# Last edge pass of a four-layer graph network: turned edge rows, one own product, paired one-hots, spread additions

## The edit

The edge attributes come in a second layout, already turned, so an edge tile is loaded with features on the partitions: 128 strided pieces of 512 bytes in place of one stretch. TensorE's transpose of it and ScalarE's copy go away. The own gate and core parts of a block stand side by side and are multiplied in one product of 256 columns. The local numbers are written twice side by side, once, so that the one-hot compares pairs of 16-bit numbers. The four additions into the sums are spread between the other VectorE work. The widening copy of the one-hot moves to the end of ScalarE's step. The gathered rows are waited for only at VectorE's addition, and their GpSimd program is `feed`, which copies the indices of ten batches at a time, where `gathers` copied those of one. For unsorted edges a new function turns the rows first; here its body is skipped.

```diff
-        def feed(pool, tag, table, order, place, got, freed):
+        def feed(pool, tag, table, order, place, got, freed, ring=ARING):
                     for r in range(ARING):
-                        if not (opening and half == 0):
-                            pool.wait_ge(freed, (turn - 1) * ARING + r + 1)
+                        slot = (half * ARING + r) % ring
+                        if not (opening and half * ARING + r < ring):
+                            pool.wait_ge(freed, turn * ARING + r - ring + 1)
...
-                        gathers(pool, tag + "o", [from_table], joined)
+                    feed(pool, tag, table, by_dst, ring, got, joined, RING)
...
-                            sp.wait_ge(joined, s - (RING - 1))
+                            sp.wait_ge(projected, s - (RING - 1))
...
-                            sp.dma_start(ering[:, r, k, :], edge_rows[bass.ds(first[k], P), :]
+                            sp.dma_start(ering[:, r, k, :], edge_t[:, bass.ds(first[k], P)]
                                          ).then_inc(edge_got[r], 16)
...
+                dve.tensor_copy(lo_pairs, by_dst["lo"][:, :].unsqueeze(2).to_broadcast([P, TILES, 2]))
...
# VectorE, one step
+                            dve.scalar_tensor_tensor(gate[r], ...).then_inc(split, 1)
                         merge(0)
-                        merge(1, 2)
+                            dve.scalar_tensor_tensor(core[r], ...).then_inc(cored, 1)
+                        merge(1)
+                            dve.tensor_tensor(in_pairs(hot_bf[r]), lanes(lane_bf), numbers(s), ALU.is_equal
+                                              ).then_inc(hot_ready, 1)
+                        merge(2)
                             dve.tensor_tensor(core[r], core[r], gate[r], ALU.mult).then_inc(sent, 1)
                         merge(3)
-                            dve.tensor_tensor(hot_bf[r], lanes(lane_bf), numbers(s), ALU.is_equal)
+                            arrived(dve, got, s - 2, (r4 - 2) % RING, 16 * U)
                             dve.tensor_tensor(both[r], zp[r][:], ring[:, (r4 - 2) % RING, :, :], ALU.add)
...
# TensorE
-                                pe.matmul(tp[0][:, k, :], hot_bf[r][:, k, :], ident_bf[:], start=True, stop=True)
-                                last = pe.transpose(tp[1][:, k, :], ering[:, r4, k, :], ident[:])
+                                last = pe.matmul(tp[r][:, k, :], hot_bf[r][:, k, :], ident_bf[:],
+                                                 start=True, stop=True)
...
-                                pe.matmul(zp[c][:, k, :], edge_t[c][:, k, :], weights["edge"][:, :],
+                                pe.matmul(zp[c][:, k, :], ering[:, (r4 - 1) % RING, k, :], weights["edge"][:, :],
                                           start=True, stop=False)
-                                for half, own in ((0, own_gate), (D, own_core)):
-                                    last = pe.matmul(
-                                        zp[c][:, k, half:half + D], hot_t[c][:, k, :],
-                                        own[:, bass.ds(block_of[k], 1), :].rearrange("p b f -> p (b f)"),
-                                        start=False, stop=(half > 0))
+                                last = pe.matmul(
+                                    zp[c][:, k, :], hot_t[c][:, k, :],
+                                    own_both[:, bass.ds(block_of[k], 1), :].rearrange("p b f -> p (b f)"),
+                                    start=False, stop=True)
...
# ScalarE
-                            act.activation(hot[r4], hot_bf[r], ACT.Copy)
                             act.wait_ge(turned, s + 1)
-                            act.activation(hot_t[r], tp[0][:], ACT.Copy)
-                            act.activation(edge_t[r], tp[1][:], ACT.Copy).then_inc(copied, 1)
+                            act.activation(hot_t[r], tp[r][:], ACT.Copy).then_inc(copied, 1)
...
+                        if within(s, BATCHES):
+                            act.activation(hot[r4], hot_bf[r], ACT.Copy).then_inc(widened, 1)
```

More of the change, by code:

```diff
@@ L160, in gnn @@
         slab_acc = sb("slab_acc", [P, SLAB])
-        slab_a = sb("slab_a", [P, SLAB])
-        slab_b = sb("slab_b", [P, SLAB])
+        slab_ab = sb("slab_ab", [P, 2 * SLAB])
+        slab_a, slab_b = slab_ab[:, 0:SLAB], slab_ab[:, SLAB:2 * SLAB]
         rings = sb("rings", [P, RING * U * 3 * D])
@@ L201, in gnn @@
         pairs = dram("pairs", [ROWS + 1, 2 * P], I32)
+        sorted_edge_t = dram("sorted_edge_t", [D, TILES * P])
         tab0 = dram("tab0", [NB * P, W_ATT])
@@ L1317, in turns @@
                             pool.indirect_dma_start(
-                                out=place[:, r, k, :], out_offset=None, in_=table,
+                                out=place[:, slot, k, :], out_offset=None, in_=table,
                                 in_offset=bass.IndirectOffsetOnAxis(
                                     ap=stage_idx[:, half * ARING + r, k:k + 1], axis=0)
-                            ).then_inc(got[r], 16)
+                            ).then_inc(got[slot], 16)
             pairs_of_turns = order["count"] // (ARING * TURNS)
@@ L1994, in _, with sort_edges, step @@
                     ordered_only(sp, body)
-        def gated(tag, table, edge_rows, own_gate, own_core, sums):
+        def sort_edges(tag, edge_rows, table_t):
+            turned, copied = sem(f"{tag}_turned"), sem(f"{tag}_copied")
+            stored = [sem(f"{tag}_stored{r}") for r in range(2)]
+            ring = rows[:, 0:RING * U * D].rearrange("p (r k f) -> p r k f", r=RING, k=U)
+            out_t = [rows2[:, r * U * P:(r + 1) * U * P] for r in range(2)]
+            with ExitStack() as local, nc.Block() as block:
+                tp = [local.enter_context(nc.psum_tensor(f"{tag}_t{r}", [P, U, P], F32)) for r in range(2)]
+                got = [sem(f"{tag}_got{r}") for r in range(RING)]
+                @block.gpsimd
+                def _(pool):
+                    ordered = is_in_order(pool)
+                    with pool.If(ordered == 0):
+                        gathers(pool, tag, [(edge_rows, by_dst["edge"], stage_edge, ring, got)], turned)
+                @block.tensor
+                def _(pe):
+                    def step(s, r):
+                        arrived(pe, got, s, r, 16 * U)
+                        if past(s, 2):
+                            pe.wait_ge(copied, s - 1)
+                        for k in range(U):
+                            last = pe.transpose(tp[r % 2][:, k, :], ring[:, r, k, :], ident[:])
+                        last.then_inc(turned, 1)
+                    ordered = is_in_order(pe)
+                    with pe.If(ordered == 0):
+                        steps(pe, BATCHES, RING, 0, step)
+                @block.vector
+                def _(dve):
+                    def step(s, r):
+                        dve.wait_ge(turned, s + 1)
+                        if past(s, 2):
+                            dve.wait_ge(stored[r], (s - r) * 8)
+                        dve.tensor_copy(out_t[r], tp[r].rearrange("p k e -> p (k e)")).then_inc(copied, 1)
+                    ordered = is_in_order(dve)
+                    with dve.If(ordered == 0):
+                        steps(dve, BATCHES, 2, 0, step)
+                @block.sync
+                def _(sp):
+                    def step(s, r):
+                        sp.wait_ge(copied, s + 1)
+                        sp.dma_start(table_t[:, bass.ds(s * (U * P), U * P)], out_t[r]).then_inc(stored[r], 16)
+                    ordered = is_in_order(sp)
+                    with sp.If(ordered == 0):
+                        steps(sp, BATCHES, 2, 0, step)
+                        for r in range(2):
+                            sp.wait_ge(stored[r], 8 * BATCHES)
@@ L1998, in gated @@
+        def gated(tag, table, edge_t, sorted_t, own_both, sums):
             hot_ready, turned, copied, joined = (sem(f"{tag}_{n}") for n in ("hot", "turned", "copied", "joined"))
@@ L2001, in gated @@
             mixed, merged, cleared, chain = (sem(f"{tag}_{n}") for n in ("mixed", "merged", "cleared", "chain"))
+            widened, cored = sem(f"{tag}_widened"), sem(f"{tag}_cored")
             ring = rows[:, :].rearrange("p (r k f) -> p r k f", r=RING, k=U)
@@ L2004, in gated @@
             home = slab_h
-            lanes = lambda a: a[:].unsqueeze(1).to_broadcast([P, U, P])
+            in_pairs = lambda a: a.rearrange("p k (l e) -> p k l e", e=2)
+            lanes = lambda a: a[:, :].rearrange("p (l e) -> p l e", e=2).unsqueeze(1).to_broadcast([P, U, P // 2, 2])
+            lo_pairs = late[:, TILES:2 * TILES].bitcast(BF16).rearrange("p (t e) -> p t e", e=2)
             pos = [0]
@@ L2017, in gated @@
             hot_t = [tiles4(work(512)) for _ in range(2)]
-            edge_t = [tiles4(work(512)) for _ in range(2)]
             soft = [tiles4(work(1024)) for _ in range(2)]
@@ L2048, in step, with sorted_step @@
                         for k in range(U):
```

(58 more changed lines are left out.)

## The computation

```python
def _L3_gnn_ref(x, edge_index, edge_attr, W_f, b_f, W_s, b_s):
    src, dst = edge_index[0], edge_index[1]
    z = jnp.concatenate([x[dst], x[src], edge_attr], axis=-1)
    gate = jax.nn.sigmoid(z @ W_f + b_f)
    core = jax.nn.softplus(z @ W_s + b_s)
    msg = gate * core
    agg = jax.ops.segment_sum(msg, dst, num_segments=x.shape[0])
    return x + agg
```

## Where the time went without the edit

| what | us |
|---|---|
| median of 3 runs | 6248.3 (6248.07 to 6255.58) |
| profiled execution, its own time | 6244.44 |
| its span | 6241.4 |
| PE / PEld busy | 4684.1 / 3765.7 |
| DVE busy | 3888.5 |
| ACT busy | 2901.7 |
| POOL busy | 3083.4 |

### One profiled run, no edit

One profiled execution on the slowest core, in us unless ns is written; L12 is line 12 of the kernel. 1 busy time (PEld: TensorE's weight loads), 2 busy tenths in 40 slices (PEclk: granted clock), 3 DMA queues, 4 the chain that ended last, 5 costly groups with the idle time before them and its releaser, 6 DMA issues. The chain is left out here.

```text
span 6241.4 us, 131196 instructions
## 1 busy us (share of the span) xinstructions
PE 4684.1 (75%) x34493; PEld 3765.7 (60%) x34494; DVE 3888.5 (62%) x12908; ACT 2901.7 (46%) x6046; POOL 3083.4 (49%) x3290
## 2 busy tenths in 40 slices
PE   0003777777772787777739999999998599999997
PEld 0002677777762777777725665445444488888886
DVE  8884666666657776777777777100000588888887
ACT  4001444444441444444426666000000499999997
POOL 3660777777764677777700000000000178888885
PEclk9998999999995899999969999999999799999998
DMA  1001222222242122222202333556555244444444
GB/s 36 1 2 44 53 54 54 54 54 54 54 44 52 44 53 53 53 53 53 53 5 114 143 143 152 203 191 207 199 191 171 80 143 140 139 139 140 138 138 118
DMA packets 347635, 594.93 MB, mean 95 GB/s; under 512 B 76767, under 2 KB 222128, under 8 KB 347216
## 3 DMA queue, kind: packets, MB, share of 16 engines
q1 hardware_dynamic: 237024, 348.44, 16.5%
q0 software_dynamic: 110192, 242.20, 16.0%
HBM read 483.72 MB, written 107.48 MB: 95 GB/s over the span
## 5 line engine op out<-in xcount | busy, mean ns | idle before, releaser
L1317 POOL DMA_INDIRECT rings<-tab,stage_idx x1840 | 1787.9, 972 | 583.2 <-issue 559.3
L1288 POOL DMA_INDIRECT rings<-tab,stage_idx x880 | 912.7, 1037 | 238.5 <-issue 199.8
L1278 POOL COPY stage_idx<-dst_idx 128x4 int32 (+1 forms) x220 | 87.8, 399 | 1793.9 <-POOLq L2188 1792.6
L1616 ACT ACTIVATE slab_b<-a_x 128x512 f32<-128x512 f32 x460 | 274.7, 597 | 1356.5 <-PE a_x L1584 1342.3
L1582 PE MATMUL a_x<-quarter,rings 128*128 128x128 f32 x3680 | 858.5, 317 | 0.0
L1523 DVE SCALAR_TENSOR_TENSOR slab_acc<-slab_acc,slab_b,a_o 128x129 f32 x1840 | 637.9, 347 | 346.9 <-PE a_o L1602 263.2
L1581 PE MATMUL a_x<-far_bf,slab_b 128*128 128x128 bf16 x1840 | 417.3, 227 | 546.8 <-DVE slab_b L1509 287.7
L1584 PE MATMUL a_x<-own,quarter 128*128 x3680 | 754.1, 289 | 0.0
L1892 PE MATMUL bs_a<-rings,slab_h 128*128 128x512 bf16 (+1 forms) x1911 | 701.5, 369 | 12.5 <-DMA rings<-adjacency 12.5
L1892 PE MATMUL bs_a<-rings,slab_b 128*128 128x512 bf16 (+1 forms) x1911 | 701.9, 369 | 0.0
L1892 PE MATMUL bs_a<-rings,slab_a 128*128 128x512 bf16 (+1 forms) x1911 | 701.7, 369 | 0.0
(11 more groups left out here) (426 smaller groups left out, 9740.8 us busy)
## 6 DMA issues: line engine op xcount, KB each, us to landing
rings<-adjacency SPq DMA_DIRECT2D x338, 512.0 KB
adjacency<-rings SPq DMA_DIRECT2D x169, 512.0 KB, 2.6
rings<-in_edge SPq DMA_DIRECT2D x880, 64.0 KB
rings<-tab,stage_idx POOLq DMA_INDIRECT x2720
tab<-rings SPq DMA_DIRECT2D x52, 131.0 KB, 2.2
tab<-rings SPq DMA_DIRECT2D x26, 256.0 KB, 2.1
grouped<-slab_acc POOLq DMA_INDIRECT x245, 2.1
out<-slab_x SPq DMA_DIRECT2D x1, 3072.0 KB
```

What stands on the lines that cost most here:

```text
L1288: pool.indirect_dma_start(out=place[:, before, k, :], out_offset=None, in_=table, in_offset=bass.IndirectOffsetOnAxis(ap=stage[:, before, ...
L1317: pool.indirect_dma_start(out=place[:, r, k, :], out_offset=None, in_=table, in_offset=bass.IndirectOffsetOnAxis(ap=stage_idx[:, half * AR ...
```

## A guess before measuring

The prediction took GpSimd's gathers to bound the last pass, at 5.27 us a batch after the change. From 6248 us it took 79 us off and added 5 us for the skipped stage: 6174 us, range 6130 to 6215 us.

## On the chip

Run time went down by 1.1%.

The changed kernel takes 6183.13 us (6182.56 to 6186.65, 4 runs), against 6251.24 us for the kernel before on the same chip (4 runs): a ratio of 0.9893 (95% interval 0.988 to 0.9907), 68.1 us less. The span of the profiled execution went from 6241.4 to 6180.9 us.

What follows compares the result with a forecast made beforehand.

Steps and rivals of the forecast that it cites:

- the gathers bound the pass: Last pass: GpSimd's gathers set the period; ScalarE, VectorE and TensorE then each need about 4.5 to 5.0 us a batch.
- index copies once in ten batches free GpSimd: Last pass, GpSimd: index copy, 0.40 us of the 5.63 us period, comes once in ten batches, as in the attention passes.
- The gain in the pass: Last pass: the period falls from 5.63 to 5.27 us a batch, 79 us less over 220 batches.
- the upper of the two bounds: Last pass: four gathers at this pass's slower 1.037 us with gaps of 0.30 us make 5.35 us a batch.
- the other engines' relief stays off the path: Last pass: ScalarE loses a 0.59 us copy, VectorE's one-hot falls from 0.69 to perhaps 0.4 us; the gathers bound.
- spreading the four additions takes out VectorE's waits between them: Last pass, VectorE: with the additions spread, its waits between them go; no separate size given.
- a full clock stays: Last pass, TensorE: it keeps its main load, so some 90% busy and a full clock should stay.
- The way to 6340 us by a clock of 0.91: Last pass: TensorE, relieved of transposes, gets clock 0.91 instead of 1.00, adding 166 us; any slower outcome had chance 0.04.
- The cost of about 5 us for the skipped sorting stage at its barrier: At the skipped sorting stage's barrier: some 5 us of the gain is given back.

## Review

### Why the prediction was nearly right, and what it missed

The main cause of the measured outcome: GpSimd's four row gathers and its index copy fill the whole period of the last pass, before and after, and the change shortened that GpSimd work by 0.30 us a batch: the index copies fell by 0.38 us, the gaps ahead of the gathers grew by 0.13 us, and the gathers themselves lost 0.05 us. From the start of the first gather to the end of the last the pass went from 1239.2 to 1184.4 us, 54.8 us less, although the first gather took 6.7 us longer; without that it is 61.5 us. These are GpSimd's groups before the change, in the window from 5400 to 5800 us:

```profile
L1288 POOL DMA_INDIRECT rings<-tab,stage_idx x284 | 293.5, 1033 | 76.5 <-issue 62.8 <-DVE slab_h L2103 13.7
L1278 POOL COPY stage_idx<-dst_idx 128x4 int32 x71 | 31.2, 439 | 0.4
```

This table adds up GpSimd per batch, from the same window of each kernel:

| kernel | gathers, 4 x (mean + gap), us | index copies, us | sum | period | ratio of time |
|---|---|---|---|---|---|
| before | 4 x (1.033 + 0.269) = 5.21 | 0.44 | 5.65 | 5.63 | 1 |
| index copies once in ten batches, rest as before | 4 x (1.049 + 0.301) = 5.40 | 0.03 | 5.43 | 5.42 | 0.9936 |
| all of the change but the index copies | 4 x (1.025 + 0.270) = 5.18 | 0.36 | 5.54 | 5.52 | 0.9964 |
| changed, unpaired one-hot | 4 x (1.097 + 0.301) = 5.59 | 0.04 | 5.63 | 5.61 | 0.999 |
| changed | 4 x (1.021 + 0.302) = 5.29 | 0.06 | 5.35 | 5.33 | 0.9893 |
| changed, two VectorE instructions reading PSUM | 4 x (0.957 + 0.301) = 5.03 | 0.03 | 5.06 | 5.05 | 0.9793 |

Sum and period agree within 0.02 us in every row. They must, since a gap is all idle time ahead of a gather. What shows that GpSimd sets the period is the length of the gaps: in all six kernels each is 0.30 to 0.32 us behind a gather and 0.16 us behind an index copy, whichever engine it is put down to. Where one gather in four was taken away, 52 of the gaps were 0.8 to 1.3 us long.

Point by point:

- That the gathers bound the pass: right. With three gathers a batch in place of four the kernel took 0.973 of the time before, with a period of 4.90 us.
- That index copies once in ten batches free GpSimd: right, and the larger part. Alone they brought 0.64 of the 1.07%. The copies were 0.40 to 0.44 us a batch, of which 0.13 came back because the gap ahead of the first gather of a batch is 0.16 us behind a copy and 0.30 otherwise; that part the prediction had.
- The gain in the pass, forecast as 0.36 us x 220 = 79 us: measured 0.30 us a batch in the window, and 61.5 us over the whole pass. This is the term that was mis-sized. The sum took 5.27 us a batch, the middle between the attention passes' gather (972 ns) and this pass's own (1,037 ns); a gather measured 1,021 ns, so the upper of the two bounds, 5.35 us, was nearly the answer (5.33).
- That the other engines' relief stays off the path, so that it enters the sum only as slack: this step was wrong in its reason. The shorter one-hot on VectorE was booked as slack; undoing it alone in the changed kernel took the ratio from 0.9893 to 0.999, about 60 us. VectorE was not on the path in the sense of a wait, since it idled 62.6 of 400 us for gathered rows in that kernel. It set the length of the gathers: a gather that starts inside a VectorE instruction with both tiles in SBUF ends some 0.82 us after that instruction, where an undisturbed one takes 0.95 us. Shortening such an instruction from 685 to 415 ns shortens what a gather can lose. Counted as time beyond 0.948 us, the gathers lost 0.34 us a batch before, 0.29 after, 0.60 with the unpaired one-hot, and 0.03 with two VectorE instructions reading PSUM.
- That spreading the four additions takes out VectorE's waits between them: right, 43.3 us of 400 before and none after. Not foreseen was what the new order does to the gathers. Call a gather met when an instruction of VectorE with both tiles in SBUF is running at its start, and held when it ends later for it. VectorE's instructions with both tiles in SBUF now start up to 0.80 us apart. A held gather ends 0.82 us after such an instruction and the next gather starts 0.30 us later, often inside the next but one of these instructions. So 46% of the met gathers followed directly on another met one, where 1% did before; with the one-hot shortened such a second one found 0.26 us of the instruction left, with the unpaired one-hot 0.46 us.
- That a full clock stays: right, 0.99 to 1.00 up to 6000 us. The way to 6340 us by a clock of 0.91 did not come about.
- The cost of about 5 us for the skipped sorting stage at its barrier: mis-sized. From the end of VectorE's last addition of the stage ahead to GpSimd's first copy of the pass it took 1.26 us before and 1.68 us after, 0.42 us more. Not foreseen was that the first gather took 7.91 us, where it took 1.19 us before:

```profile
4955.18 1.19 POOL L1288 DMA_INDIRECT rings<-tab,stage_idx  x1 [0.76 <-POOL stage_idx L1278]
...
4960.06 7.91 POOL L1319 DMA_INDIRECT rings<-tab,stage_idx  x1 [0.91 <-POOL stage_idx L1304]
```

  The four kernels that have the skipped stage and the new index copies all show 7.91 us here; with the indices copied batch by batch the first two copies took 8.02 us together, where they took 0.33 us before. With the new index copies alone in the kernel before, the first gather took 1.19 us. So it is not the index copies; what it is stays open.
- A term that the sum did not have: the end of the pass. From the end of the last gather to the end of the kernel it was 47.0 us before and 36.5 us after, 10.5 us less. It was 47.6 us with the new index copies alone in the kernel before, and 36.4 to 36.5 us in the changed kernel with the indices copied batch by batch, with the unpaired one-hot, and with the two operands in PSUM. With three gathers a batch, where GpSimd waits for the others, it was 47.0 us. That fits the later wait for gathered rows: before, TensorE waited for them two steps ahead of VectorE's addition, and two periods are 10.7 us. No run changed that wait alone.

Together, 61.5 - 6.7 - 0.4 + 10.5 = 64.9 us. The two profiled spans differ by 60.5 us (the medians by 68.1; executions of the kernel before lie up to 11 us apart); the other 4.4 us were lost ahead of the pass, where the five kernels with the same code up to there lie 11 us apart (the last addition ends between 4946.0 and 4957.3 us).

That the total of 6174 us came so near 6183 is in part luck: the gain in the pass was taken 17.5 us too large and the start some 2 us too cheap, and the shorter end, 10.5 us, was not in the sum. The wrong reason about VectorE cost little, because the gather's length had been taken between two measured means, which already held such collisions.

With the unpaired one-hot the changed order of VectorE's work is slower (0.999) than the old order with the same index copies (0.9936). The gathers met are about as many in 400 us, 130 and 125, but lose more, 1.277 against 1.189 us: 45% of them followed directly on another met one, where 20% did in the old order. So the 60 us of the shorter one-hot hold for the changed order; what it would bring in the old order was not run.

### What to carry to other kernels

When GpSimd's gathers fill the period, count every instruction of its queue per batch, small index copies too, and stage indices for many batches at once. Then compare the shortest with the mean gather: a difference is time lost to something beside it. If VectorE instructions with both inputs in SBUF run at the gathers' starts, shorten them or let one operand come from PSUM, and look at their spacing, since a held gather decides what the next one meets. An engine with idle time can still be what makes the limiting one slow.

### What the runs showed of the hardware

- An undisturbed gather of 128 rows of 1 KB occupies GpSimd 0.948 us, and the next starts 0.30 us after its end: 1.25 us each. A gather met by a two-tile SBUF instruction of VectorE took up to 1.49 us and ended 0.81 to 0.85 us after that instruction. It is held only if that instruction began before it: in the changed kernel one starting at 5547.75 us, 0.11 us into the gather of 5547.64 us, left it at 0.95 us.
- The comparison of 16-bit numbers with the repeated operand laid out in pairs took 415 ns against 685 for the same 128 x 512 elements. The Trainium skill, page "VectorE: DVE Perf Modes", section "What auto-detection actually checks", says the faster one-port mode is taken if every tensor is 16-bit with step one or minus one; the two durations agree with that.
- One product of 256 columns took about the same time as two of 128 in sequence: the pair of an edge and an own product takes about 0.86 us a tile in the changed kernel, in steps of 0.43 us (5601.22, 5601.65, 5602.08 us), where the three products took 0.88 us before. Joining the two products relieved the weight loads of these products, from 279.4 us of 400 for 71 batches to 220.2 us for 75, but hardly the products themselves.
- Reading the turned edge rows in 128 pieces of 512 bytes at a long stride took 20.4% of the DMA engines' time in the window, against 16.1% for as large pieces from one stretch, for 6% more batches. It cost no wait.
